# A drain between TensorE's matmuls and its semaphores in a two-hop graph network

## The edit

In the helpers `transposes` and `products`, in `count` and in `look`, the semaphore that the last matmul of a group incremented is now incremented by a drain instruction of TensorE placed behind that matmul. In `count` the group is one matmul. The helper `products` is also used by the node chunks at the start.

```diff
--- before.py
+++ after.py
@@ -671,17 +671,17 @@
 
                 for t in range(0, n, KT):
                     for k in range(t, min(t + KT, n)):
-                        last = te.transpose(psT[0:w, t // KT, (k - t) * P:(k - t) * P + parts], row(k),
+                        te.transpose(psT[0:w, t // KT, (k - t) * P:(k - t) * P + parts], row(k),
                                             ident[0:parts, 0:parts])
-                    last.then_inc(tr, 1)
+                    pe.drain().then_inc(tr, 1)
 
             def products(n, parts, w, pr):
 
                 half = -(-n // 2)
                 for k in range(n):
-                    last = te.matmul(psP[0:parts, k // half, (k % half) * w:(k % half + 1) * w],
+                    te.matmul(psP[0:parts, k // half, (k % half) * w:(k % half + 1) * w],
                                      vT[:, k * P:k * P + parts], V[:, 0:w], start=True, stop=True)
-                last.then_inc(pr, 1)
+                pe.drain().then_inc(pr, 1)
 
             def node_transposes(j):
 
@@ -757,7 +757,8 @@
                 for k in range(KS // 2) if half == 0 else range(KS // 2, n):
                     pe.wait_ge(s_sgn, t0 + k + 1)
                     te.matmul(psC, sign_lo[:, (s0 + k) % KS, :], sign_hi[:, (s0 + k) % KS, :],
-                              start=static and t0 + k == 0, stop=True, skip_group_check=True).then_inc(s_cnt, 1)
+                              start=static and t0 + k == 0, stop=True, skip_group_check=True)
+                    pe.drain().then_inc(s_cnt, 1)
 
             def look(j, sums):
 
@@ -771,16 +772,16 @@
                         pe.wait_ge(s_took, j * 4 + g - 1)
                     for c in range(HB):
                         for n in range(2):
-                            last = te.matmul(psR[g % 2][0:HH, 0:w], row_t[:, n, c, :], hot_lo[:, c, 4 * g * P:4 * g * P + w],
+                            te.matmul(psR[g % 2][0:HH, 0:w], row_t[:, n, c, :], hot_lo[:, c, 4 * g * P:4 * g * P + w],
                                              start=c == 0 and n == 0, stop=c == HB - 1 and n == 1)
-                    last.then_inc(s_look, 1)
+                    pe.drain().then_inc(s_look, 1)
                 pe.wait_ge(s_took, j * 4 + 4)
                 pe.sem_inc(s_turn_pe, 1)
                 if not (isinstance(j, int) and j < 4):
                     pe.wait_ge(s_rank, j)
                 for k in range(K):
-                    last = te.matmul(sums[:, k:k + 1], chosen[0:HH, k * P:(k + 1) * P], ones[0:HH, 0:1], start=True, stop=True)
-                last.then_inc(s_sum, 1)
+                    te.matmul(sums[:, k:k + 1], chosen[0:HH, k * P:(k + 1) * P], ones[0:HH, 0:1], start=True, stop=True)
+                pe.drain().then_inc(s_sum, 1)
 
             def first_hop(i, static):
                 for b in range(2):
```

## The computation

```python
def _agg(ent, rel, head, tail, etype, fc_w, fc_b):
    n = ent.shape[0]
    a_input = jnp.concatenate([ent[head], ent[tail]], axis=-1)
    e_input = jnp.sum((a_input @ fc_w.T + fc_b) * rel[etype], axis=-1)
    e = jax.nn.leaky_relu(e_input, negative_slope=0.2)
    m = jax.ops.segment_max(e, head, num_segments=n)
    exp_e = jnp.exp(e - m[head])
    denom = jax.ops.segment_sum(exp_e, head, num_segments=n)
    alpha = exp_e / denom[head]
    agg = jax.ops.segment_sum(ent[tail] * alpha[:, None], head, num_segments=n)
    return agg + ent
...
for _ in range(N_HOPS):          # N_HOPS = 2
    ent = _agg(ent, relation_emb, head, tail, edge_type, fc_w, fc_b)
    norm = jnp.linalg.norm(ent, axis=-1, keepdims=True)
    ent = ent / jnp.maximum(norm, EPS)
...
x = _layernorm(x + ent, axis=-1)   # ent: what the two hops return for x
```

## The kernel as it stood

| what | value |
|---|---|
| median of three runs | 2600.53 us (2595.01 to 2602.56) |
| the profiled execution: its time, its span | 2605.05 us, 2603.0 us |
| busy: PE, DVE, ACT, POOL | 44%, 70%, 33%, 64% |
| gathers, line 585, GpSimd | x1176, 1066 ns each, 1254.1 us |
| indirect writes, line 633, GpSimd | x392, 989 ns each, 387.6 us |
| lookup matmuls, line 774, TensorE | x896, 516 ns each, 300.3 us |
| products, line 682, TensorE | x1586, 390 ns each, 319.5 us |
| count matmuls, line 759, TensorE | x392, 519 ns each, 167.2 us |
| mean granted TensorE clock | 0.574 of full |

### One profiled run, no edit

One profiled execution on the slowest core, in us unless ns is written; L12 is line 12 of the kernel. 1 busy time (PEld: TensorE's weight loads), 2 busy tenths in 40 slices (PEclk: granted clock), 3 DMA queues, 4 the chain that ended last, 5 costly groups with the idle time before them and its releaser, 6 DMA issues. The chain is left out here.

```text
span 2603.0 us, 22247 instructions
## 1 busy us (share of the span) xinstructions
PE 1144.3 (44%) x4597; PEld 839.6 (32%) x4597; DVE 1830.4 (70%) x3681; ACT 854.4 (33%) x1585; POOL 1657.8 (64%) x1607
## 2 busy tenths in 40 slices
PE   4587832443434434343342562555445444445400
PEld 3576831232222313222231451333333323333300
DVE  5977785657566565656557657888888888888863
ACT  1233313556555554555554221111111111111111
POOL 1000007777777777777777735777777777777776
PEclk8556555555555555555555565666666666566655
DMA  2334333443535444354443423333333323232210
GB/s 69 84 105 125 105 86 71 110 134 96 140 100 132 128 102 132 96 142 106 122 123 95 124 80 104 97 95 96 94 94 95 96 82 86 83 94 81 68 49 13
DMA packets 91815, 255.95 MB, mean 98 GB/s; under 512 B 31782, under 2 KB 39047, under 8 KB 91771
## 3 DMA queue, kind: packets, MB, share of 16 engines
q1 hardware_dynamic: 41403, 183.66, 23.1%
q0 software_dynamic: 50368, 71.78, 12.5%
HBM read 157.76 MB, written 102.23 MB: 100 GB/s over the span
## 5 line engine op out<-in xcount | busy, mean ns | idle before, releaser
L585 POOL DMA_INDIRECT area<-rows,gi x1176 | 1254.1, 1066 | 408.6 <-issue 381.0
L633 POOL DMA_INDIRECT out<-area,place x392 | 387.6, 989 | 119.4 <-issue 118.8
L774 PE MATMUL psR<-area,row_t 128*98 128x512 f16 (+1 forms) x896 | 300.3, 516 | 350.0 <-DVE area L1199 316.5
L682 PE MATMUL psP<-V,vT 65*125 65x40 f32 (+1 forms) x1586 | 319.5, 390 | 128.5 <-ACT vT L838 115.5
L682 PEld LDWEIGHTS psP<-V,vT 65*125 65x125 f32 (+1 forms) x1586 | 312.2, 306 | 146.9 <-ACT vT L838 126.6
L774 PEld LDWEIGHTS psR<-area,row_t 128*98 128x98 f16 x896 | 157.0, 184 | 486.5 <-DVE area L1199 329.6
L759 PE MATMUL psR<-area 128*128 128x392 f16 x392 | 167.2, 519 | 323.4 <-ACT area L879 323.4
L1344 DVE TENSOR_TENSOR sc<-area 128x280 f32<-128x280 f32 x28 | 12.6, 451 | 364.4 <-DMA area<-rows,gi 364.4
L879 ACT ACTIVATE area<-iota_h,half_hi 128x392 f16<-128x392 f16 x392 | 237.5, 606 | 0.0
L782 PE MATMUL psT<-ones,area 98*128 98x1 f32 x700 | 152.6, 352 | 173.2 <-DVE area L1199 173.2
L916 ACT ACTIVATE area<-area 128x896 f32<-128x896 f32 x84 | 79.8, 950 | 444.2 <-DVE area L1279 294.1
(11 more groups left out here) (289 smaller groups left out, 2472.7 us busy)
## 6 DMA issues: line engine op xcount, KB each, us to landing
rows<-area SPq DMA_DIRECT2D x50, 787.5 KB
area<-tail_digits SPq DMA_DIRECT2D x28, 896.0 KB, 4.4
rows<-area SPq DMA_DIRECT2D x28, 735.0 KB, 3.5
area<-rows SPq DMA_DIRECT2D x28, 735.0 KB
area<-rows SPq DMA_DIRECT2D x25, 787.5 KB
area<-rows,gi POOLq DMA_INDIRECT x1176
head_xs<-area SPq DMA_DIRECT2D x28, 448.0 KB, 2.5
area<-head_xs SPq DMA_DIRECT2D x28, 448.0 KB
```

Of the source, the lines that this page charges most:

```text
L585: pool.indirect_dma_start(out=to[:, b, k, 0:tab.shape[1]], out_offset=None, in_=tab, in_offset=bass.IndirectOffsetOnAxis(ap=gi[:, b, n, k: ...
L633: pool.indirect_dma_start(out=out, out_offset=bass.IndirectOffsetOnAxis(ap=place[:, b, k:k + 1].bitcast(U32), axis=0), in_=rowO[:, b, k, 0 ...
L682: last = te.matmul(psP[0:parts, k // half, (k % half) * w:(k % half + 1) * w], vT[:, k * P:k * P + parts], V[:, 0:w], start=True, stop=True)
L774: last = te.matmul(psR[g % 2][0:HH, 0:w], row_t[:, n, c, :], hot_lo[:, c, 4 * g * P:4 * g * P + w], start=c == 0 and n == 0, stop=c == HB ...
```

## Forecast, written ahead of the run

GpSimd's own issue of transfers was taken to bound both hops, and the chain through TensorE's products and VectorE's sort the start. 2600.5 + 2 (start) + 0.5 (seam) = 2603 us, range 2593 to 2617 us.

## Timing with the edit

About level: a run takes 0.35% more time than it did.

The changed kernel took 2610.58 us (median of 22 runs, 2601.04 to 2615.25) against 2600.15 us before (22 runs, 2593.67 to 2612.69). The ratio is 1.0035, 95% interval 1.0024 to 1.0046: some 9 us more, with 6 to 12 us in the interval (the two medians differ by 10.4 us). The profiled execution of after took 2616.35 us (span 2614.4), 6 us over its own median, that of before 2605.05 us, 5 us over its own.

What follows compares the result with a forecast made beforehand.

Steps and rivals of the forecast that it cites:

- The term that was too small: Start, node chunks: each of 25 drains lengthens the chain to the first gather by 0.1 to 0.2 us, 2.5 to 5 us.
- the share let through: Start: slack before some of VectorE's seven waits for transposes hides part of 2.5 to 5 us, leaving 2 us.
- The seam: Between the hops, where GpSimd waits: a few more drains, under 1 us, entered in the sum as 0.5 us.
- The second hop: Second hop: no cost; five drains a chunk at 0.4 us make 2 us, under VectorE's 2.8 us of slack.
- The count drains of the first hop: First hop: 16 of 21 drains a chunk; all 21 under 9 us, inside VectorE's 13.9 us wait for gathered rows.
- One premise: First hop: GpSimd waits for nothing but its own issue, with one gap of up to 6.5 us.
- The class held likeliest: Whole kernel: time within 0.3% of before, chance 0.75.
- The rival named as the strongest: Start: a drain costs some 0.8 us, so 25 add 20 us, about 2620 us; slower by over 0.3% had 0.20.

## Looking back

### Why the prediction was nearly right, and which term was too small

**The main cause.** With a drain between them, TensorE's next group of matmuls starts later, and at the start of the kernel TensorE is what VectorE's sort waits for. With drains behind the products of the 25 node chunks alone, the kernel took 2605.66 us against 2599.04 us, ratio 1.0030, where the whole change gave 1.0035; with the whole change but those it took 2603.71 against 2599.49 us, ratio 1.0019. Alone they give 0.30% (8 us), and leaving them out takes 0.16% away (4 us); the parts do not add up exactly, within intervals of 0.11 to 0.15% either way. In two traces with these drains the first gather came 356.4 and 354.1 us after the inputs had landed, in six without them 349.9 to 353.2 us, mean 351.3: 3.9 us later. The other part that the traces show is the seam between the hops, 2.2 us longer (50.24 to 52.43 us).

**Not the clock.** The rival is TensorE's clock, which also moves the start. The moments at which VectorE takes the turned keys tell the two apart. Two in a row, before and then after:

```profile
132.22 0.69 DVE L1097 COPY AE<-psR 128x512 f32<-128x512 f32 x1 [6.07 <-PE psR L713]
...
170.25 0.69 DVE L1097 COPY AE<-psR 128x512 f32<-128x512 f32 x1 [13.49 <-PE psR L713]
```

```profile
132.81 0.69 DVE L1098 COPY AE<-psR 128x512 f32<-128x512 f32 x1 [6.29 <-PE psR L713]
...
171.54 0.69 DVE L1098 COPY AE<-psR 128x512 f32<-128x512 f32 x1 [14.19 <-PE psR L713]
```

A round is the time from one of its waits for turned keys to the next; each trace has six. The long ones, like this one (granted clock 0.54 in both kernels), take 38.02 or 38.03 us in all 20 cases without the node chunks' drains and 38.73 or 38.74 us in all 7 cases with them: 0.70 us more. Their mean granted clock is 0.54 in 25 of the 27 and 0.59 in two without the drains. Rounds in which the clock rose in the products (mean 0.60 to 0.65) are shorter, 34.9 to 35.6 us without the drains and 35.6 to 36.2 us with them, 0.65 us more on the mean. A trace has three or four long rounds, which accounts for most of the spread of the start. With three of them the start takes 349.9 to 350.9 us without these drains and 354.1 us with them, with four 352.8 and 353.2 us without and 356.4 us with: some 3.5 us more either way.

**How the drain costs.** In the node chunks' part of TensorE's timeline, before:

```profile
200.40 3.89 PE L682 MATMUL psP<-V,vT 65*125 65x40 f32 x32 [0.66 <-ACT vT L849]
204.09 1.10 PE L713 MATMUL psR<-ident,AE 128*128 128x128 f32 x4
```

and after:

```profile
202.11 4.36 PE L682 MATMUL psP<-V,vT 65*125 65x40 f32 x32 [0.66 <-ACT vT L850]
206.54 1.11 PE L713 MATMUL psR<-ident,AE 128*128 128x128 f32 x4
```

Before, the key transposes start 0.20 us before the modelled end of the products (200.40 + 3.89 = 204.29); after, 0.07 us behind it (206.47). Over all node chunks the median distance from the products to what follows went from -0.20 to +0.23 us, so a drain there takes 0.43 us of TensorE's stream; where the key transposes follow, as in these rows, it went from -0.20 to +0.08 us, 0.28 us. The hand-over itself is hardly later: ScalarE's copy of the products starts 0.04 us behind their end before and 0.06 us after, and at the seam its first copy of the transposes starts 1.13 us behind the first transpose before and 1.14 us after. What the drain delays is the next group, not the one that it signals. The Trainium skill tells in "TensorE: Matmul & The Clock Gate", section "Step-by-step: what each phase is for", that the emptying of one matmul overlaps the filling of the next, so that a stream costs less than single matmuls. The traces agree in kind: count matmuls 0.33 us apart stand 0.72 us apart with a drain between them. That further drains in a row cost only 0.07 us each (0.85, 1.19 and 1.40 us between copies with none, one and four) fits it as well. That the lost overlap makes up the whole price of a drain is argued, not shown.

**The term that was too small: the price of one drain at the start.** The prediction took 0.1 to 0.2 us for a drain in the node chunks, a figure for which it named no row and which no run shows. That made 2.5 to 5 us for 25, and it let 2 us of it through. The drains took 0.43 us in 17 places and 0.28 us in 7, some 9.3 us in all; the one that is left stands ahead of a wait of 22 to 24 us for VectorE's keys, and its price cannot be seen. Not all of it reached the path. Seven of the 25 stand ahead of the six rounds, which began 101.2 and 101.7 us after the inputs had landed with these drains and 101.1 to 101.7 us without them: they cost nothing. Each round has three of them, 0.43 + 0.43 + 0.28 = 1.14 us, of which 0.70 us was passed on. About 0.4 us went into TensorE's own wait for the next keys, whose median fell from 5.13 to 4.72 us. Six times 0.70 is 4.2 us. VectorE's seven waits for turned keys agree: they sum to 58.7 and 55.8 us with these drains and to 51.3 to 54.3 us, mean 52.7, in six traces without them, 4.5 us more. So the mechanism was right, that slack hides a part, and the share let through too (under a half); the size of a drain was put two to four times too small.

**The seam** was put at under 1 us and was 2.2 us. It holds a full chunk's transposes and products on the only path: 1.0 us came from the three drains between groups of transposes (from their start to the products 3.74 us before, 4.71 us after), 0.3 us at the products, the rest from the lookup sums ahead of them, partly by the clock.

**Right: the two hops.** The second hop was said to cost nothing, since GpSimd's transfers are never short of work there; it took 1011.6 to 1012.1 us in all eight traces, with five more drains a chunk or none. The count drains of the first hop were said to be hidden behind gathered rows; alone they gave a ratio of 1.0000, though a drain doubled the spacing of those matmuls that stood in a row (0.33 to 0.72 us); the others stand 0.80 us apart with or without it, at ScalarE's pace. One premise was not quite right: GpSimd does wait for data there, once in four chunks, until earlier rows have landed (25.4 us in six gaps before). No drain is shown to have moved that.

**Forecast and measurement.** 2603 us was forecast, 2610.58 us measured, inside 2593 to 2617 us. Of the change itself 2.5 us was forecast and some 9 us measured; the range, from 10 us below to 14 us above the forecast, held the result by its width. The class held likeliest, within 0.3%, was missed narrowly: the ratio is 1.0035, and its interval, 1.0024 to 1.0046, spans the border. The rival named as the strongest, a dear drain paid 25 times at the start, was right in kind, at 0.28 to 0.43 us instead of 0.8.

**What stays open.** The start's 3.9 and the seam's 2.2 us make 6.1 of some 9 us, or 5.7 with the start at the same clock. The one pair of traces has 7.4 us more between the first hop's gathers, but the same stretch varied between 1134.7 and 1144.9 us in the seven other traces, and was shortest (1134.7 us) with four drains behind each of its groups, so it is not shown that drains lengthen it. The 1150.4 us of the whole change is above all of them, in an execution 6 us over its median. Of its 7.4 us over the trace of before, 2.8 us lie in six long gaps (25.4 to 28.2 us) and the rest in gathers that took longer themselves; without the gaps it stands at 1122.2 us, where the seven others have 1117.5 to 1120.4 us. Whether the missing 3 us are a small systematic part there or lie within the uncertainty of the ratio (3 us either way) was not settled.

### What to carry to other kernels

Let the last matmul of a group carry the semaphore; a drain in its place does not hand over earlier and takes 0.28 to 0.43 us from TensorE's next group. That was free where TensorE had slack in the loop. It was paid where TensorE's stream was on the path: in full in the seam, 0.70 of every 1.14 us in the rounds of the start. Price an instruction once per place where the path really passes, not once per execution: here 392 of the drains cost nothing that shows and 25 cost about 4 us.

### What the runs showed of the hardware that was not expected

**Gathers are lengthened by VectorE.** In the first hop 180 of 784 gathers took over 1.2 us where the median is 0.94 us, and those fall on the same operations of VectorE in each chunk. In the second hop, where the large ones of these operations have an operand in PSUM, 1 of 392 gathers and none of 392 writes did. Timeline of the kernel before, in the first hop and then in the second:

```profile
998.40 1.79 DVE L1369 TENSOR_TENSOR XI<-area,ex 128x910 f32<-128x910 f32 x1
999.06 1.90 POOL L585 DMA_INDIRECT area<-rows,gi  x1 [0.30 <-issue]
...
1000.23 2.19 DVE L1371 TENSOR_TENSOR_SCAN SM<-decay,XI 128x975 f32<-128x975 f32 x1
...
1001.27 1.91 POOL L585 DMA_INDIRECT area<-rows,gi  x1 [0.30 <-issue]
```

```profile
1873.28 1.75 DVE L1369 TENSOR_TENSOR XI<-area,psP 128x910 f32<-128x910 f32 x1 [1.06 <-ACT psP L905]
1873.50 0.98 POOL L633 DMA_INDIRECT out<-area,place  x1 [0.30 <-issue]
1874.79 0.98 POOL L633 DMA_INDIRECT out<-area,place  x1 [0.30 <-issue]
```

Beside the operation with both inputs in SBUF the gather took 0.96 us longer; beside the one with an input in PSUM (`psP`) a write took its usual 0.98 us. Together the 784 gathers took over 140 us more than 784 times 0.94 us in the kernel before. The Trainium skill tells of a shared port between the two engines in "SBUF — State Buffer", section "Who interferes with whom", and that an operation of VectorE with two SBUF inputs contends with GpSimd's reads. The trace agrees with that, at 1.90 against 0.94 us. The same section reports no stall of transfers from GpSimd by such an operation; the gathers here were held up, and the measurement decides.

**A long gap every 112 gathers.** Each fourth chunk of the first hop has, behind its first gather, a gap of 2.1 to 6.9 us in which GpSimd stands still, while the rows of the chunk before are still landing. The view calls it issue, but it ends at a fixed distance behind that landing: VectorE takes the landed rows at 1037.37 us, and GpSimd resumes 1.71 us later.

```profile
1037.37 0.45 DVE L1344 TENSOR_TENSOR sc<-area 128x280 f32<-128x280 f32 x1 [17.80 <-DMA area<-rows,gi]
1039.08 0.94 POOL L585 DMA_INDIRECT area<-rows,gi  x1 [6.55 <-issue]
```

In all 48 gaps of the eight traces the distance is 1.70 or 1.71 us. So the first hop's gathers do depend, once in four chunks, on when rows land. Six such gaps sum to 15.7 to 28.2 us in the eight traces. Without them the same 784 gathers take 1117.5 to 1122.2 us, so these gaps make most of the spread of the first hop from one execution to another.

**TensorE's clock moves 2.8 us at one place.** The same 28 product passes took 6.20 us at a granted clock of 0.50 and 3.38 us at 0.98, and a seam with drains behind its lookups and sums was for that reason 2.4 us shorter than one without any.
